# Attention's fp32 probability products in two pieces of 256 queries; 16 instead of 32 rows riding along in the experts' second tiles

**Profile.** How to read it: one execution, slowest core, us unless ns; L and a number is a source line. 1 busy time by engine, 2 the same in 40 slices (tenths; PEclk the granted TensorE clock), 3 DMA queues, 4 the chain that set the end, 5 groups by cost and what they waited for, 6 DMA issues and landing times.

```text
span 403.7 us, 9351 instructions
## 1 busy us (share of the span) xinstructions
PE 381.3 (94%) x3805; PEld 236.7 (59%) x3806; DVE 245.1 (61%) x496; ACT 209.5 (52%) x397; POOL 137.2 (34%) x137
## 2 busy tenths in 40 slices
PE   8999888999999999998989999999999999999992
PEld 3465552333333333433433334999899998997991
DVE  7887979889889898589799210776133241230310
ACT  4569656877868787466667988221111111212120
POOL 7339885130403115021137212017442212413321
PEclk9999999999999999999999999999999999999997
DMA  7326014573582919612024396602632121321342
GB/s 249 109 100 98 20 39 83 80 223 104 132 264 69 319 15 317 187 47 97 2 88 149 91 414 181 201 15 85 201 67 40 29 51 28 44 43 23 37 119 26
DMA packets 22824, 45.25 MB, mean 112 GB/s; under 512 B 4464, under 2 KB 15472, under 8 KB 21936
## 3 DMA queue, kind: packets, MB, share of 16 engines
q0 software_dynamic: 9280, 30.41, 27.0%
q1 hardware_dynamic: 13116, 14.00, 13.3%
q10 hardware_dynamic: 388, 0.27, 0.2%
HBM read 23.76 MB, written 15.59 MB: 97 GB/s over the span
## 4 chain that ended last, share of the span: by engine, by line
PE 62%; DVE 21%; issue 4%; ACT 4%; DMA 4%; POOL 2%; SPq 1%; ACTq 1%; DVEq 0%; POOLq 0%
PE psum L1515 59%; DVE mem L1197 13%; ACT mem L1007 3%; POOL xg_d L781 2%; DMA mem<-x 1%; DVE mem L1142 1%; DMA mem<-xg_d 1%; PE psum L1828 1%; DMA xg_d<-mem 1%; PE psum L1676 1%; DVE mem L1245 1%; PE psum L1702 1%; PE psum L1720 1%; ACTq L981 0%; DVE mem L1152 0%
## 5 line engine op out<-in xcount | busy, mean ns | idle before, releaser
L1515 PE MATMUL psum<-mem 98*32 98x512 bf16 (+12 forms) x3673 | 368.5, 392 | 12.8 <-DVE mem L1197 6.5
L1515 PEld LDWEIGHTS psum<-mem 98*32 98x32 bf16 (+7 forms) x3673 | 223.2, 126 | 146.1 <-ACT mem L1007 35.4
L1197 DVE TENSOR_REDUCE mem<-psum 128x1 f32<-128x1024 f32 x128 | 152.1, 1218 | 27.2 <-PE psum L1515 26.8
L1007 ACT ACTIVATE mem<-psum 128x512 f32<-128x512 f32 x256 | 138.5, 610 | 46.8 <-PE psum L1515 45.4
L1032 ACT ACTIVATE mem<-psum 128x384 f32<-128x384 f32 (+3 forms) x32 | 15.1, 471 | 72.5 <-PE psum L1515 72.5
L805 POOL DMA_INDIRECT sum_d<-mem x17 | 26.7, 1570 | 68.6 <-ACT mem L1040 48.0
L753 POOL DMA_DIRECT2D mem<-gate_up x21 | 15.4, 740 | 76.2 <-DMA mem<-mem 76.2
L1384 DVE COPY mem<-mem 128x3 f32<-128x3 f32 x18 | 3.3, 185 | 54.7 <-PE psum L1828 54.7
L1397 DVE TENSOR_TENSOR mem<-mem,psum 128x384 f32<-128x384 f32 (+3 forms) x32 | 16.8, 527 | 29.9 <-ACT mem L1035 27.9
L1040 ACT ACTIVATE mem<-psum,mem 128x256 f32<-128x256 f32 x18 | 8.5, 473 | 41.0 <-PE psum L1515 41.0
L781 POOL DMA_INDIRECT xg_d<-mem x16 | 15.9, 993 | 7.3 <-issue 4.5
(11 more groups left out here) (136 smaller groups left out, 197.1 us busy)
## 6 DMA issues: line engine op xcount, KB each, us to landing
xg_d<-mem POOLq DMA_DIRECT2D x8, 1036.0 KB, 12.1
mem<-gate_up POOLq DMA_DIRECT2D x8, 688.0 KB, 5.1
mem<-gate_up POOLq DMA_DIRECT2D x8, 624.0 KB, 6.9
mem<-down POOLq DMA_DIRECT2D x4, 1024.0 KB, 9.2
mem<-mem SPq DMA_DIRECT2D x54, 64.0 KB, 2.8
mem<-mem SPq DMA_DIRECT2D x18, 128.0 KB, 4.5
mem<-xg_d SPq DMA_DIRECT2D x16, 129.5 KB, 2.2
mem<-x SPq DMA_DIRECT2D x4, 256.0 KB, 4.3
```

Source lines behind the costliest of these rows:

```text
L1007: nc.scalar.activation(prob[:, t % 8], psum[:, score_bank(n, t)], ACT.Exp, scale=HD ** -0.5).then_inc(exp_ready, 1)
L1197: V.tensor_reduce(mx[:, par, k:k + 1], banks(2 * (k % 2), 2), AX.X, ALU.max).then_inc(max_ready, 1)
L1515: return nc.tensor.matmul(*a, **k)
```

**Timings so far.**

| | before |
|---|---|
| median time of three runs | 407.31 us |
| the profiled execution's own time | 405.84 us |
| span of its trace | 403.7 us |
| TensorE (PE) busy | 381.3 us, 94% |
| VectorE (DVE) busy | 245.1 us, 61% |
| ScalarE (ACT) busy | 209.5 us, 52% |
| GpSimd (POOL) busy | 137.2 us, 34% |
| chain that ended last, by engine | PE 62%, DVE 21%, ACT 4%, DMA 4% |

**Task.**

```python
# x: 1024 tokens x 256; 16 heads of 16; 8 experts with 688 hidden columns, 2 per token
x = x + attention(layernorm(x))          # softmax(q k^T / 4) v, mixed per head with a linear attention
h = layernorm(x)
top_v, top_i = top_k(h @ router_w.T, 2)
probs = softmax(top_v)
# for each token and each of its two experts e:
#   x += probs[e] * (silu(h @ gate_w[e].T) * (h @ up_w[e].T)) @ down_w[e].T
```

**Patch.**

`product` gets its 512 queries in two pieces of 256: the first in the step where the product was, the second in the next one. Only the first piece of the first key block has the start flag. The copy of the sums out of PSUM on ScalarE moves one step on. In the last 40 steps (from `TAIL` on) both pieces stay in one step. `UR` becomes 16, `CAP` 272 and the second tiles 144 rows wide; the shared tile keeps its four blocks of 32 partitions (`QUAD`) and fills 16 of each, a constant masking the others. The lists in DRAM have 1152 instead of 1024 rows each.

```diff
-UR = 32
-PER = P // UR
+UR = 16
+QUAD = 32
+PER = P // QUAD
+LIST = T + P
 CAP = 2 * P + UR
...
-NSLOT = (E * T) + P
+NSLOT = E * LIST + P
...
-                        row = (PER * e + j) * T + 2 * P
-                        sp.dma_start(xg[UR * j:UR * j + UR, x % 2], xg_d[row:row + UR, :]).then_inc(xg_in[x % 2], 16)
+                        row = (PER * e + j) * LIST + 2 * P
+                        sp.dma_start(xg[QUAD * j:QUAD * j + UR, x % 2], xg_d[row:row + UR, :]).then_inc(xg_in[x % 2], 16)
...
-                    fill(e * T, (e + 1) * T)
+                    fill(e * LIST, (e + 1) * LIST)
...
-                if r == (3 if isinstance(n, int) and n >= TAIL else 1) and t > 3:
+                if r == (3 if isinstance(n, int) and n >= TAIL else 2) and t > 3:
                     osb_copy(u - 1, (t // STEPS - 1) % 2)
...
-                    V.tensor_copy(xgT[:, par, :, P:], xgT_m[:, :, UR * j:UR * j + UR])
+                    V.tensor_copy(xgT[:, par, :, P:], xgT_m[:, :, QUAD * j:QUAD * j + UR])
...
-                    link(V.tensor_tensor(off[:, K:], m[:, 1:2], pad, ALU.subtract))
+                    link(V.scalar_tensor_tensor(out=off[:, K:], in0=m[:, 1:2], scalar=pad, in1=const[:, C_SHARED:C_SHARED + 1],
+                                                op0=ALU.subtract, op1=ALU.mult))
...
-            def product(i, g):
+            def product(i, g, halves=(0, 1)):
...
-                for j in range(4):
-                    ins = mm(psum[32 * j:32 * j + 32, 6], vst[:, g // 8 % 2, kb, j], prob[:, (4 * g + j) % 8],
-                             start=(kb == 0), stop=(kb == 7), skip_group_check=True)
-                ins.then_inc(av_ps, 1)
+                for q in halves:
+                    c = slice(q * HALF // 2, (q + 1) * HALF // 2)
+                    for j in range(4):
+                        ins = mm(psum[32 * j:32 * j + 32, 6, c], vst[:, g // 8 % 2, kb, j], prob[:, (4 * g + j) % 8, c],
+                                 start=(kb == 0 and q == 0), stop=(kb == 7), skip_group_check=True)
+                if 1 in halves:
+                    ins.then_inc(av_ps, 1)
...
-                if t > 1 and t % 4 == (3 if isinstance(n, int) and n >= TAIL else 1):
-                    product(i, t // 4 - 1)
+                if n >= TAIL:
+                    if t % 4 == 3:
+                        product(i, t // 4 - 1)
+                elif t > 4 and t % 4 in (1, 2):
+                    product(i, (t - 1) // 4 - 1, (t % 4 - 1,))
...
-                        o = slice(0, P) if len(es) == 1 else slice(UR * j, UR * j + UR)
+                        o = slice(0, P) if len(es) == 1 else slice(QUAD * j, QUAD * j + UR)
                         ins = mm(psum[o, to, 0:H], hidT(slots[j])[0:n, c, r], dn[0:n, c, e], start=(c == 0),
                                  stop=(c == len(FB) - 1), skip_group_check=len(es) > 1)
```

More of the change, by code:

```diff
@@ L69 @@
 C_LIST = C_TOK + TT
-NCONST = C_LIST + E
+C_SHARED = C_LIST + E
+NCONST = C_SHARED + 1
 def constants():
@@ L87, in constants @@
     c[:, C_TOK:C_TOK + TT] = np.arange(TT) * P + p[:, None]
-    c[:, C_LIST:C_LIST + E] = e * T
+    c[:, C_LIST:C_LIST + E] = e * LIST
+    c[:, C_SHARED] = p % QUAD < UR
     inv_freq = np.float32(1) / np.float32(10000) ** (np.arange(0, H, 2, dtype=np.float32) / np.float32(H))
@@ L577, in load_xg @@
                     for j in range(PER):
-                        row = (PER * e + j) * T + 2 * P
-                        sp.dma_start(xg[UR * j:UR * j + UR, x % 2], xg_d[row:row + UR, :]).then_inc(xg_in[x % 2], 16)
+                        row = (PER * e + j) * LIST + 2 * P
+                        sp.dma_start(xg[QUAD * j:QUAD * j + UR, x % 2], xg_d[row:row + UR, :]).then_inc(xg_in[x % 2], 16)
                 else:
-                    row = e * T + (P if kind == "B" else 0)
+                    row = e * LIST + (P if kind == "B" else 0)
                     sp.dma_start(xg[:, x % 2], xg_d[row:row + P, :]).then_inc(xg_in[x % 2], 16)
@@ L614, in _ @@
                     with sp.If_lt(sp.to_reg(i), more):
-                        row = sp.value_load(row_i[0:1, bass.ts(i, 1)], min_val=0, max_val=E * T)
+                        row = sp.value_load(row_i[0:1, bass.ts(i, 1)], min_val=0, max_val=E * LIST)
                         sp.dma_start(xg[:, 0], xg_d[bass.ds(row, P), :]).then_inc(more_in, 16)
@@ L767, in _ @@
                 for e in FILLS[u]:
-                    fill(e * T, (e + 1) * T)
+                    fill(e * LIST, (e + 1) * LIST)
                 if u == NQ - 1:
-                    fill(E * T, NSLOT)
+                    fill(E * LIST, NSLOT)
                 pool.wait_ge(av_ps, 8 * u + 8)
@@ L1469, in _ @@
             link(V.tensor_reduce(tiles, cmp_j, AX.X, ALU.add))
-            V.tensor_scalar(delta, tiles, -1.0, float(T // P), ALU.mult, ALU.add)
+            V.tensor_scalar(delta, tiles, -1.0, float(LIST // P), ALU.mult, ALU.add)
             link(V.tensor_tensor(cmp, tiles.unsqueeze(1).to_broadcast([P, E, E]),
@@ L1484, in _ @@
             link(V.tensor_scalar(ex_n, ex_r, float(P), float(CAP), ALU.mult, ALU.add))
-            V.tensor_scalar(row_i, ex_n, float(E * T), None, ALU.min).then_inc(more_ready, 1)
+            V.tensor_scalar(row_i, ex_n, float(E * LIST), None, ALU.min).then_inc(more_ready, 1)
             take_meta(3)
```

**Effect.** Faster: a run takes 1.6% less time than it did.

The changed kernel took 400.85 us, the median of four runs (399.27 to 401.05), against 407.14 us of the kernel before in the same comparison: ratio 0.9837, interval 0.9806 to 0.9868, that is 5.4 to 7.9 us less. Its profiled execution took 400.9 us, with a span of 398.7 us. The indirect additions of the experts' rows are 17 to the sum and 3 to the output, as before, so the loop for rows beyond the capacity was not entered.

A forecast was written before the change was run, and what follows sets the result against it. TensorE was taken to bound the kernel in both the experts' second tiles and attention's products. 407.3 less 4.7 (tiles) and 2 (products) gave 400.6 us, between 396.5 and 405.4.

The forecast's parts named there:

- TensorE bounds the second tiles, and 16 columns less give 4.7 us: Experts' second tiles: TensorE streams 56 records in 8.76 us without a gap, so 144 of 160 columns saves 4.7 us.
- two bounds: Second tiles' gate and up matmuls: 5.5 us saved if time goes by columns, 4.1 us halfway to the 128-column records' time.
- Pieces of the product give 2 us: Attention's 64 products: two pieces spread the longest block over two steps, up to 4 us where TensorE limits, counted as 2.
- a price: Attention's products: two pieces of eight records, 61 ns each, cost 0.98 us against 1.04 us for the whole product.
- spreading the long block would free ScalarE: Attention: the product, 1.04 us without a new tile for ScalarE, is spread over two steps; part of the 2 us.
- a wait of 0.40 us of ScalarE for TensorE: At attention's product block: ScalarE waits 0.40 us for TensorE, read as a sign that the long block holds it up.
- Later units would lose by the delayed second piece: Attention's later units: VectorE's reductions more often set the pace, so the second piece delays the next step; no separate size.
- An expert with more than 272 tokens would cost about 30 us: Loop at the end: an expert's rest runs serially, about 30 us, ending near 431 us; 0.18 for slower overall.

**Why the prediction was right, and which term was mis-sized.**

The forecast was 400.6 us, 6.7 us less than before: 4.7 us from the experts' second tiles and 2 us from attention's products. The main cause of the measured gain of 6.3 us is the width of TensorE's matmuls in the experts' second tiles: each of the eight tiles took 8.01 us instead of 8.60 us, 4.7 us in all. With the narrower tiles alone the kernel took 401.67 us against 406.68 us, and with all of the change but the matmuls 160 columns wide again it went back to 404.81 us and to tiles of 8.60 us.

**TensorE bounds the second tiles, and 16 columns less give 4.7 us: right, in mechanism and in size.** The size was a value picked between two bounds, 4.1 us (halfway between the 160- and 128-column groups) and 5.5 us (in proportion to columns), and no row pointed at a place between them, so that it was met this closely is partly luck. (The working is loose: 352 records times 11 to 13 ns are 3.9 to 4.6 us; the 4.1 us are half the difference of the groups' busy times.) The tile lost 0.59 us over 44 records, 13.4 ns a record, 26.8 ns for an fp32 matmul of two records. The Trainium skill says in "FP8 and Floating Point Precision", section "TensorE Precision Notes", that true fp32 takes four passes through the array. The Trainium skill says in "TensorE: Matmul & The Clock Gate", section "Back-to-back issue gap", that a matmul by itself takes its columns over 2.4 in ns, and 2.5 ns more, at the full clock. An estimate from both pages of the Trainium skill is 16 x 4 / 2.4 = 26.7 ns. The trace agrees, with 26.8 ns. Neither bound was the better guide: halfway to the 128-column records is 11 ns a record less, in proportion 15 ns, and 13.4 ns were measured.

**Pieces of the product give 2 us: right in direction, mis-sized.** With the product in two pieces alone the kernel took 405.8 us against 406.68 us, 0.3 to 1.9 us less, and by the trace attention was shorter by 0.75 us. Two things went into the 2 us. One was a price: two pieces were to cost 0.98 us instead of 1.04 us, both from the busy time of a group divided by its number. But busy times of a group on TensorE overlap with their neighbours: the products' own busy time rose by 9.7 us (66.4 to 76.1) while a middle unit became 0.07 us shorter. From the start of a product's first matmul to the start of the next block the whole product held TensorE for 0.86 us and a piece for 0.43 us (medians of 63 and 103 in the traces before and after), so the pieces saved nothing. The Trainium skill says in "Perfetto Trace Analysis", section "Identifying the Most-Contended Engine", that matmul busy share is no good measure of how near TensorE is to its limit, because matmuls are pipelined. The trace agrees: a middle unit with TensorE busy for 22.12 of 22.37 us took eight more pieces in 2.80 us, 0.35 us each, which is less than the 0.43 us that a piece holds TensorE.

The other was that spreading the long block would free ScalarE. Its sign, a wait of 0.40 us of ScalarE for TensorE, was misread: TensorE had itself just waited 0.39 us for GpSimd there, and after the change that wait was longer, 0.89 us. Behind products ScalarE did wait, 0.48 and 0.43 us in the same unit, and the change did take waits away (TensorE's weight loads waited 17.3 us for exponentials instead of 35.4 us), but in the middle units the sum of TensorE's work ends last, and a wait under a running matmul is not on the path. What was gained there is 0.07 us a unit. The largest part found of the 0.75 us comes at the start of the first unit, where later scores catch up and VectorE's reductions set the pace: the whole product stood between the two score tiles that one reduction needs, and VectorE waited 0.67 us for it; with half a product there it waited 0.25 us. With only the first two products in pieces this 0.42 us came in full at the first of them, and 0.26 us of it were left at the end of attention. Where the remaining third of a microsecond comes from was not isolated, and the copy of the sums, which moved by one step with the pieces, was not tried by itself.

That the sum came within 0.3 us of the measured 400.85 us, with this term at less than half of its size in the run that had it alone, is partly luck: the measured gain has an interval of 5.4 to 7.9 us, and the two parts measured alone make 5.0 and 0.9 us.

**Later units would lose by the delayed second piece:** by less than 0.1 us each. The unit in which VectorE has most side work went from 30.82 to 30.88 us, the next from 28.59 to 28.68 us.

**An expert with more than 272 tokens would cost about 30 us:** it didn't happen; the numbers of the indirect additions are the same in both traces. Its price wasn't tried.

**What to carry to other kernels.**

Where TensorE streams without a gap, a column less in every matmul comes off the end in full, here 1.7 ns for each column of an fp32 matmul (26.8 ns for 16), so padding that rides along is worth counting. That holds until another chain ends last: here the additions to DRAM now end with TensorE. Evening out an engine's work pays only where another engine's wait for it is on the path: look for the reduction or copy that starts after a block, not for the number of waits. Where four tiles run side by side, as here, busy time over count is no price for TensorE work; take it from start to start, or issue the work once more and read the stage.

**What the runs showed that was not expected.**

TensorE's clock fell in some executions and not in others ahead of attention, with the same work in front of it. The kernel before (window, length, busy times of PE, PEld, DVE, ACT, POOL, granted clock, DMA share):

```profile
50.00:52.00 2.00, 1.17 (x4) 0.19 (x4) 1.90 (x7) 0.00 (x0) 0.29 (x1) 1.00 0.00 0
52.00:54.00 2.00, 1.93 (x14) 1.77 (x15) 2.00 (x3) 0.25 (x1) 2.00 (x3) 1.00 0.03 3
54.00:56.00 2.00, 1.83 (x21) 1.51 (x23) 1.43 (x2) 1.68 (x4) 2.00 (x2) 1.00 0.04 9
```

The changed kernel:

```profile
50.00:52.00 2.00, 1.10 (x5) 0.30 (x4) 1.90 (x7) 0.00 (x0) 0.55 (x1) 1.00 0.00 0
52.00:54.00 2.00, 2.00 (x10) 2.00 (x10) 2.00 (x2) 0.51 (x1) 2.00 (x3) 0.52 0.07 11
54.00:56.00 2.00, 2.00 (x12) 1.56 (x11) 0.43 (x2) 1.42 (x4) 2.00 (x3) 0.63 0.01 1
```

In both TensorE was busy for just over half of the two microseconds from 50 us. In the changed kernel's execution it then ran at about the lower level (1.2 GHz, 0.52 of full speed) for some microseconds, and the batch of 136-column matmuls at the start of attention came at 58.46 us instead of 57.29 us. From the batch ahead of it, which began at 52.07 us before and at 51.81 us after, it is 5.22 us before and 6.65 us after: the lower clock cost 1.4 us. That is about what lies between the two profiled executions (4.9 us apart) and the medians (6.3 us apart): a single pair of traces has to be compared stage by stage.

The change need not be the cause: with only the first two products in pieces the clock stayed up, and with the narrower tiles alone, which leave attention as it was, it fell to 0.50. Among 23 executions of the kernel before, the eight with a mean granted clock of 0.994 or more had a median of 405.5 us, the thirteen with 0.990 or less 407.0 us; what decides it was not isolated.
